# Attention probabilities from a second, key-by-query score product instead of transposed ones

**Profiler page.** The page is one execution under the profiler, slowest core; times in us unless marked ns, Lnnn a source line. Parts: engine busy times, 40 slices in busy tenths (PEclk is TensorE's granted clock), DMA queues, the critical chain, the costliest instruction groups (busy, mean ns, idle before and its releaser), DMA issues. The chain is left out here.

```text
span 21132.7 us, 550866 instructions
## 1 busy us (share of the span) xinstructions
PE 17552.8 (83%) x137040; PEld 9696.9 (46%) x137040; DVE 18357.3 (87%) x95073; ACT 14547.3 (69%) x36439; POOL 9613.0 (45%) x18053
## 2 busy tenths in 40 slices
PE   7888888888888888888888888888888888888888
PEld 5666654444444444444444444444444444444444
DVE  3333359999999999999999999999999999999998
ACT  2222237777777777777777777777777777777777
POOL 0000015555555555555555555555555555555555
PEclk7666668888888888888888888888888888888888
DMA  1000000000000000000000000000000000000000
GB/s 32 17 16 17 16 12 5 5 5 5 5 5 5 5 5 5 5 5 5 5 5 5 5 5 5 5 5 5 5 5 5 5 5 5 5 5 5 5 5 4
DMA packets 520528, 146.68 MB, mean 7 GB/s; under 512 B 439995, under 2 KB 507926, under 8 KB 516694
## 3 DMA queue, kind: packets, MB, share of 16 engines
q1 hardware_dynamic: 516886, 106.31, 2.6%
HBM read 76.98 MB, written 29.20 MB: 5 GB/s over the span
## 5 line engine op out<-in xcount | busy, mean ns | idle before, releaser
L883 ACT ACTIVATE space<-bank,hrow 128x384 f32<-128x384 f32 x12672 | 7102.5, 581 | 411.0 <-PE bank L592 326.2
L1314 DVE FIND_INDEX8 idx<-vals,left 128x8 uint16<-128x192 f32 x17424 | 5918.0, 352 | 0.0
L592 PE MATMUL bank<-ab,spread 128*128 128x192 f16 x25344 | 4700.1, 277 | 1161.7 <-ACT space L883 1093.0
L1311 DVE MAX8 vals<-left 128x8 f32<-128x192 f32 x17424 | 5325.7, 347 | 120.8 <-DVE left L1317 118.4
L1317 DVE MATCH_REPLACE8 left<-vals,left 128x192 f32<-128x192 f32 x15840 | 5309.3, 343 | 0.0
L592 PEld LDWEIGHTS bank<-ab,spread 128*128 128x128 f16 x25344 | 2016.5, 104 | 4730.9 <-ACT space L883 2351.2
L1062 POOL TENSOR_TENSOR space<-space,mask 128x384 f32<-128x384 f32 x3168 | 2884.0, 910 | 2693.4 <-ACT space L889 2693.4
L603 PE MATMUL zbank<-space,xbd 128*32 128x192 f32 x50688 | 3877.7, 383 | 0.7 <-ACT space L883 0.3
L879 ACT ACTIVATE mask<-bank,hrow 128x384 bf16<-128x384 f32 x3168 | 1844.8, 582 | 2088.4 <-PE bank L587 2014.6
L587 PE MATMUL bank<-low,spread_l 128*128 128x192 f16 x12672 | 1885.9, 281 | 1545.4 <-ACT low L870 1210.9
L587 PEld LDWEIGHTS bank<-low,spread_l 128*128 128x128 f16 x12672 | 1140.6, 108 | 2430.9 <-ACT space L883 1756.8
(11 more groups left out here) (158 smaller groups left out, 25752.2 us busy)
## 6 DMA issues: line engine op xcount, KB each, us to landing
space<-in_x SPq DMA_DIRECT2D x64, 594.0 KB, 4.6
xbd<-xn_scratch SPq DMA_DIRECT2D x1584, 6.0 KB, 1.7
h_scratch<-hout SPq DMA_DIRECT2D x64, 148.5 KB
ht<-h_scratch SPq DMA_DIRECT2D x99, 96.0 KB, 1.9
xn_scratch<-xn SPq DMA_DIRECT2D x99, 96.0 KB, 1.7
hres<-h_scratch SPq DMA_DIRECT2D x99, 96.0 KB, 1.9
out<-ot SPq DMA_DIRECT2D x99, 96.0 KB, 1.7
edn<-in_ed_w SPq DMA_DIRECT2D x2, 1152.0 KB
```

The source lines that it names most:

```text
L592: ins = mm(banks[1 + n % 2][:, i * D:(i + 1) * D], spread[:, g % HALFG, :], ab[:, par, g // HALFG, :, :].rearrange("p e k -> p (e k)"), st ...
L883: af(onehot[:, j, :], src, ACT.Relu, bias=hrow[:, 0:1]).then_inc(s_oh, 1)
L1311: ve.max(v[e], src[e]).then_inc(dch, 1)
L1314: ve.max_index(idx[:, par, e, 8 * r:8 * r + 8], v[e], src[e]).then_inc(dch, 1)
```

**Old kernel.**

| | before |
|---|---|
| time, median of 3 runs | 21151.03 us (21140.53 to 21151.58) |
| the profiled execution: time, span | 21134.59 us, 21132.7 us |
| TensorE busy over the span | 17552.8 us (83%) |
| VectorE busy | 18357.3 us (87%) |
| ScalarE busy | 14547.3 us (69%) |
| GpSimd busy | 9613.0 us (45%) |
| mean granted TensorE clock | 0.828 |

**Task.**

```python
h = _layernorm(h)
qkv = h @ w_qkv.T + b_qkv          # q, k, v: [12, 198, 16] for each image
q = q * 16 ** -0.5
attn = softmax(q @ k.T + 1.0, axis=-1)
out = attn @ v                     # then w_out, b_out and the residual
```

**Change tried.** The scores are still made with queries on partitions and reduced to each query's minimum, which now goes to column 16 of the head's 32 columns in `mx`. TensorE turns that block for each group (`turn_max`), and VectorE subtracts it from `qT` (`less_max`); rows 17 to 31 of each head are zero, and row 16 of k is 1.0 through the bias. A second product with keys on partitions (`scores_turned`) then gives scores less the query's minimum, and ScalarE writes their exponentials straight to `eT`, both halves in one instruction. The transposes of the probabilities, their copies and `probs` are gone. The patch product of the next image is split into four pieces that stand between the score products, it uses bank 1 in place of 7, and the third group's q and k and the values come after the first group's scores. The index patterns of `qk`, `pv` and `copy_pv` follow the new banks.

```diff
-        mx = sb("mx", [HALF, 2, HEADS])
-        probs = sb("probs", [HALF, 4, 2, SEQ])
+        mx = sb("mx", [HALF, 2, 3, 128])
...
-            def patches(par, k):
-                pe.wait_ge(s_xin[par], (k + 1) * 16)
-                for j in range(2):
-                    o = banks[7][0:HALF, j * D:(j + 1) * D]
+            def patches(par, k, j, chunks):
+                if chunks[0] == 0 and j == 0:
+                    pe.wait_ge(s_xin[par], (k + 1) * 16)
+                o = banks[1][0:HALF, j * D:(j + 1) * D]
+                if chunks[0] == 0:
                     mm(o, sel[:, j * HALF:(j + 1) * HALF], rows3[:, :], start=True, stop=False)
-                    for c in range(PK):
-                        ins = mm(o, xin[:, par, c, j * HALF:(j + 1) * HALF], w_patch[:, c, :],
-                                 start=False, stop=(c == PK - 1))
-                ins.then_inc(sa_h, 1)
+                for c in chunks:
+                    ins = mm(o, xin[:, par, c, j * HALF:(j + 1) * HALF], w_patch[:, c, :],
+                             start=False, stop=(c == PK - 1))
+                if chunks[-1] == PK - 1 and j == 1:
+                    ins.then_inc(sa_h, 1)
             def image(n, next_par=None, next_k=None):
+                def next_patches(j, chunks):
+                    if next_par is not None:
+                        patches(next_par, next_k, j, chunks)
+                def qk(g, bank):
+                    for qk in range(2):
+                        for c in range(2):
+                            ins = mm(banks[bank][:, qk * SEQ:(qk + 1) * SEQ], w_qk[:, c, qk, g, :],
+                                     a_xT[0:DC, c, :], start=(c == 0), stop=(c == 1))
+                    ins.then_inc(sa_qk, 1)
+                def scores(g):
+                    pe.wait_ge(sa_q, n * 3 + (g + 1))
+                    pe.wait_ge(sa_k, n * 3 + (g + 1))
+                    for j in range(2):
+                        for i in range(4):
+                            if g and j == 0:
+                                pe.wait_ge(sa_mx, n * HEADS + (4 * g - 3 + i))
+                            r = 32 * i
+                            ins = mm(banks[4 + i][0:HALF, j * SEQ:(j + 1) * SEQ],
+                                     qT[r:r + 32, g, j * HALF:(j + 1) * HALF], kT[r:r + 32, g, :],
+                                     start=True, stop=True)
+                            if j:
+                                ins.then_inc(sa_s, 1)
+                def turn_max(g):
+                    pe.wait_ge(sa_mx, n * HEADS + 4 * (g + 1))
+                    for j in range(2):
+                        ins = tr(banks[(2, 3, 0)[g]][:, j * HALF:(j + 1) * HALF],
+                                 mx[:, j, g, :], ident[0:HALF, 0:HALF])
+                    ins.then_inc(sa_mt, 1)
+                def scores_turned(g):
+                    pe.wait_ge(sa_q2, n * 3 + (g + 1))
+                    for j in range(2):
+                        for i in range(4):
+                            if j == 0:
+                                if g:
+                                    pe.wait_ge(sa_e, n * HEADS + (4 * g - 3 + i))
+                                else:
+                                    pe.wait_ge(sa_mx, n * HEADS + (9 + i))
+                            r = 32 * i
+                            ins = mm(banks[4 + i][0:HALF, j * SEQ:(j + 1) * SEQ],
+                                     kT[r:r + 32, g, j * HALF:(j + 1) * HALF], qT[r:r + 32, g, :],
+                                     start=True, stop=True)
+                            if j:
+                                ins.then_inc(sa_s2, 1)
+                def pv(g):
+                    pe.wait_ge(sa_e, n * HEADS + 4 * (g + 1))
+                    if g == 2:
+                        pe.wait_ge(sa_q2, n * 3 + 3)
+                    o = banks[3][:, 0:SEQ] if g == 2 else banks[2][:, g * SEQ:(g + 1) * SEQ]
+                    for jk in range(2):
+                        for i in range(4):
+                            h, r = 4 * g + i, 32 * i
+                            ins = mm(o[r:r + 32, :], vaug[:, jk, h, :], eT[:, h % 8, jk, :],
+                                     start=(jk == 0), stop=(jk == 1), tile_position=(0, r))
+                    ins.then_inc(sa_pv, 1)
                 pe.wait_ge(sa_x, n * 2 + 2)
                 for c in range(2):
                     for j in range(2):
@@ -461,68 +528,33 @@
                                  a_x[:, j, c * DC:(c + 1) * DC], ident[0:HALF, 0:HALF])
                 ins.then_inc(sa_t, 1)
                 pe.wait_ge(sa_xT, n + 1)
-                for g in range(3):
-                    for qk in range(2):
-                        for c in range(2):
-                            ins = mm(banks[2 + g][:, qk * SEQ:(qk + 1) * SEQ], w_qk[:, c, qk, g, :],
-                                     a_xT[0:DC, c, :], start=(c == 0), stop=(c == 1))
-                    ins.then_inc(sa_qk, 1)
+                qk(0, 2)
+                qk(1, 3)
+                scores(0)
                 pe.wait_ge(sa_out, n)
+                qk(2, 0)
                 for j in range(2):
-                    o = banks[0][0:HALF, j * D:(j + 1) * D]
+                    o = banks[2][0:HALF, j * D:(j + 1) * D]
                     for c in range(2):
                         r = DC + 1 - c
                         ins = mm(o, a_xT[0:r, c, j * HALF:(j + 1) * HALF], w_v[0:r, c, :],
                                  start=(c == 0), stop=(c == 1))
                 ins.then_inc(sa_v, 1)
-                pe.wait_ge(sa_q, n * 3 + 3)
-                pe.wait_ge(sa_k, n * 3 + 3)
-                def scores(g):
-                    for j in range(2):
-                        for i in range(4):
-                            if g and j == 0:
-                                pe.wait_ge(sa_e, n * HEADS + (4 * g - 3 + i))
-                            r = 32 * i
-                            ins = mm(banks[4 + i][0:HALF, j * SEQ:(j + 1) * SEQ],
-                                     qT[r:r + 32, g, j * HALF:(j + 1) * HALF], kT[r:r + 32, g, :],
-                                     start=True, stop=True)
-                            if j:
-                                ins.then_inc(sa_s, 1)
-                def turn_probs(g):
-                    for h in range(4 * g, 4 * g + 4):
-                        pe.wait_ge(sa_e, n * HEADS + (h + 1))
-                        if h >= 2:
-                            pe.wait_ge(sa_tc, n * HEADS + (h - 1))
-                        for jk in range(2):
-                            for jq in range(2):
-                                ins = tr(banks[3 * (h % 2)][0:HALF, jk * SEQ + jq * HALF:jk * SEQ + (jq + 1) * HALF],
-                                         probs[:, h % 4, jq, jk * HALF:(jk + 1) * HALF], ident[0:HALF, 0:HALF])
-                        ins.then_inc(sa_tt, 1)
-                def pv(g):
-                    pe.wait_ge(sa_tc, n * HEADS + 4 * (g + 1))
-                    o = banks[2][:, 0:SEQ] if g == 2 else banks[1][:, g * SEQ:(g + 1) * SEQ]
-                    for jk in range(2):
-                        for i in range(4):
-                            h, r = 4 * g + i, 32 * i
-                            ins = mm(o[r:r + 32, :], vaug[:, jk, h, :], eT[:, h % 8, jk, :],
-                                     start=(jk == 0), stop=(jk == 1), tile_position=(0, r))
-                    ins.then_inc(sa_pv, 1)
-                scores(0)
+                scores(1)
+                next_patches(0, (0, 1, 2))
                 pe.wait_ge(sa_va, n + 1)
-                scores(1)
-                turn_probs(0)
+                turn_max(0)
                 scores(2)
+                next_patches(0, (3, 4, 5))
+                turn_max(1)
+                scores_turned(0)
+                next_patches(1, (0, 1, 2))
+                turn_max(2)
+                scores_turned(1)
+                next_patches(1, (3, 4, 5))
                 pv(0)
-                turn_probs(1)
+                scores_turned(2)
                 pv(1)
-                turn_probs(2)
-                if next_par is not None:
-                    patches(next_par, next_k)
                 pv(2)
...
                 for h in range(HEADS):
-                    act.wait_ge(sa_mx, n * HEADS + (h + 1))
-                    if h >= 4:
-                        act.wait_ge(sa_tt, n * HEADS + (h - 3))
-                    for j in range(2):
-                        ins = af(probs[:, h % 4, j, :], banks[4 + h % 4][0:HALF, j * SEQ:(j + 1) * SEQ],
-                                 ACT.Exp, bias=mx[:, j, h:h + 1], scale=-1.0)
-                    ins.then_inc(sa_e, 1)
+                    act.wait_ge(sa_s2, n * HEADS + (h + 1))
+                    if h == 8:
+                        act.wait_ge(sa_pv, n * 3 + 1)
+                    af(eT[:, h % 8, :, :].rearrange("p j s -> p (j s)"), banks[4 + h % 4][0:HALF, 0:2 * SEQ],
+                       ACT.Exp, scale=-1.0).then_inc(sa_e, 1)
...
```

(65 more changed lines are left out.)

**Estimate beforehand.** The prediction took TensorE to bound the attention stage, the only one changed. Per image, shorter waits (2 us, 130 us in all) and a higher clock (7.5 us, 480 us) made 610 us: 20,540 us, range 20,120 to 20,980 us.

**Outcome.** Run time went down by 4.6%.

| | before | after |
|---|---|---|
| time, median of 4 runs | 21145.78 us (21133.54 to 21151.58) | 20175.42 us (20173.89 to 20187.35) |
| the profiled execution: time, span | 21134.59 us, 21132.7 us | 20175.85 us, 20174.1 us |
| mean granted TensorE clock | 0.828 | 0.858 |

The ratio is 0.9542 with a 95% interval of 0.953 to 0.9554: 970 us less.

A forecast was written before the change was run, and what follows sets the result against it.

The forecast's parts named there:

- TensorE bounds the stage, and what VectorE and ScalarE lose is worth little: Attention stage: TensorE busy 881 of 1000 us, VectorE 396, ScalarE 248, so relieving the latter two gains little by itself.
- The larger term is the clock; a mean near 0.80 saves 7.5 us an image: Attention stage: TensorE's mean clock rises from 0.65 to near 0.80, 40 us become 32.5 us an image, 480 us in all.
- The waits shrink by 2 us: Attention stage: patch and value products fill most of the 2.3 us of waits an image; 2 us, 130 us in all.
- The exchange of transposes for the second product is about a draw (-11.1 + 10.0 + 1.4 us): TensorE, per image: transposes removed 11.1 us, second score product adds 10.0 us, six small transposes 1.4 us; busy time about equal.
- Busy time was forecast at 32.5 us an image: Attention stage: 40 us of TensorE work per image takes 32.5 us at a mean clock near 0.80.
- Gaps make the clock fall, and dense work without many transposes holds it: Attention stage: q/k, scores, values and patches become one dense run without the many transposes, giving a mean clock near 0.80.
- The rival, a longer chain that stalls TensorE by 2 to 3 us more: Attention stage: clock stays 0.65, longer chain stalls TensorE 2 to 3 us more per image; about 21,300 us; chance 0.08 for slower.

**Why the prediction was right, and which terms were mis-sized.**

The main cause of the measured 970 us is TensorE's clock in the attention stage: its mean rises from 0.65 to 0.84, which takes the time at 2.4 GHz from 30% to 68%. By an estimate from these figures, the 40.5 us of busy time an image before (881 of 1000 us, at 45.9 us an image) would take 31.3 us at 0.84 if all of it followed the clock, which is 9.2 of the 15.2 us that an image became shorter. The clock rises chiefly because pieces of the next image's patch product, which use all 128 rows of the array, now stand between the score and value products. With those pieces put back into one block the kernel took 20994.37 us and the clock was 0.60. With the old order in full and the new method it took 20818.95 us at 0.68; the same kernel with twelve useless 128-row products an image took 20392.45 us at 0.95, and with 32-row ones in the same places 20982.48 us at 0.68. The new order alone, with the probabilities still transposed, took 20481.82 us at 0.80, which is 657 us of the gain; the new method alone gave 320 us. The method named in the change's title is thus the smaller half.

The forecast was 20,540 us with 20,120 as its lower bound; the measured 20175.42 us is 365 us less. Its steps, one by one:

- *TensorE bounds the stage, and what VectorE and ScalarE lose is worth little.* After the change TensorE is busy for 889 of 1000 us of the stage and VectorE for 405.
- *The larger term is the clock; a mean near 0.80 saves 7.5 us an image.* Right in kind and near in size: the mean came to 0.84, worth 1.5 us more by the same reckoning. Among the products that the change leaves as they were, first scores (6.5 to 3.3 us), patches (9.7 to 5.8) and values times probabilities (4.1 to 2.6) lose 8.5 us, and q/k and the output product, which fall into the stretch at 1.2 GHz, take 1.2 us more. Not all of this is the clock, as the next point says.
- *The waits shrink by 2 us.* Counted idle time per image fell from 5.5 to 3.4 us. The busy time holds further waits, which the prediction did not see: the third group's first scores ran for 2.60 us before, at 0.50, while such a group takes 1.66 us at that clock where nothing holds it up (in the kernel with 32-row products added). In the changed kernel it runs for 1.43 us at 1.00, against 0.93 us without waits.
- *The exchange of transposes for the second product is about a draw (-11.1 + 10.0 + 1.4 us).* This step failed. It added two rows of score products, and two of transposes, whose times overlap, and its price for a score product held waits. Counted once, the transposes took 9.8 us before. At 0.50 and without waits the second product takes 5.0 us and the six small transposes 1.7 (in the kernel with 32-row products added): 3.1 us less an image, or by an estimate 1.9 us at the forecast mean of 0.80, some 120 us in all. In the changed kernel the two take 3.5 and 1.0 us. Busy time was forecast at 32.5 us an image and came to 27.3; this term and the clock at 0.84 explain 3.4 of the 5.2 us between them, by this estimate. No run splits the other 1.8 us; the waits inside the score products fit it.
- *Gaps make the clock fall, and dense work without many transposes holds it.* As a reason for the clock this step failed in its main part, so that a mean near the forecast 0.80 was partly luck. With 32-row products added TensorE worked densely from 1523.8 to 1540.7 us, with four small transposes in it, and stayed at 1.2 GHz; with 128-row ones in the same places it was busy for 1.08 of 2 us in the tail and stayed at 2.4 GHz. With all 48 transposes left in and only the order changed the mean was 0.80. Transposes have some part: made as ordinary products in the kernel before, with nothing else changed, they took the clock from 0.65 to 0.76, though the doubled instructions, 13.4 us in place of 9.8, used the gain up (21109.68 us in one run), and may themselves have helped the clock.
- *The rival, a longer chain that stalls TensorE by 2 to 3 us more.* It did not come: the counted idle time fell in every run of the new method, to 2.7 to 3.4 us an image.

On the transposes the Trainium skill ("TensorE: Matmul & The Clock Gate", Part 4: PE-mode transpose) says that transpose-mode work does not count as a busy TensorE in the same way; the rise from 0.65 to 0.76 agrees with it, within the limit just named. The same page of the Trainium skill (section "Why this matters for your kernels") advises keeping TensorE continuously busy to get the full rate. Here the dense stretch from 1523.8 to 1540.7 us, with 32-row products added, ran at 0.50, so by the measurement busy time alone was not enough. Part 3 of that page of the Trainium skill says that products in distinct row groups run at the same time; the trace agrees, as the two rows of the old scores add up to 217.7 us but cover 141.2 us.

What stays open: why one of four runs with the single patch block was 227 us faster than the others, and why that order is slower than the old one with the same block. The earlier scores split the run of q/k and value products there, which fits, but no run takes it alone. It is open, too, what about the rows counts: four score products of 32 rows that start within 0.02 us of each other use 128 rows between them, and the clock stayed at 0.50 all the same. The 32 columns of the value products were not varied.

**What to carry to other kernels.**

Where TensorE bounds a stage and its granted clock is well below 1, look in 2 us stretches at which products stand before each rise and fall, and try spreading the products of 128 rows among those of 32; here the same pieces in one block cost 819 us. A stretch that is full is not yet a fast one. Before pricing a product from its rows, check whether the rows overlap, because busy time that is split by buffer counts concurrent work twice, and compare its length with the shortest one at the same clock, because busy time can hold waits (2.60 us in place of 1.66 for one group of scores).

**What the hardware showed that was not expected.**

- Score products of 32 rows, added products of 32 rows and value products in 32 columns, with four small transposes between them, kept TensorE dense from 1523.8 to 1540.7 us at 1.2 GHz, and the clock came up only within the patch block that followed (0.74 from 1544 to 1546 us).
- Added work made a kernel faster: twelve 128-row products an image, 5.9 us of busy time (172.8 us for 705 instructions, 24 an image), shortened the image from 40.9 to 34.3 us.
- One program ran in 20768 us and in 20995 us on the same chip, with mean clocks of 0.84 and 0.81 to 0.83: with the same instructions in the same order the time of one program differed by 1%.
